# First attention of an audio tower on one core: probabilities turned by a transpose, row sums applied to the value sums, convolution taps in later slots

## Chip, cores and metric

One NeuronCore of a Trainium2 chip runs the whole program in one launch. The time is the device time in microseconds (us) of that core; lower is better. All data are fp32 except the stacked parts of queries and keys, which are bf16.

## What is computed

A batch of 16 sequences of 750 steps and 192 channels passes five layers with residual sums. The change is in the second one. The first makes `h` (375 steps, 192 channels):

```python
h = depthwise_conv(x, K=7) + b; h = relu(pointwise(h)); h = maxpool(h, 2)
y = real(fft2(h)); h = layernorm(y) * gamma + beta            # token mixing
```

and the first attention (12 heads of 16 channels, N = 375) reads its layernorm:

```python
attn = einsum('bhnd,bhmd->bhnm', q, k) * scale + pos_bias      # bias by clipped distance
attn = softmax(attn, axis=-1)
out = einsum('bhnm,bhmd->bnhd', attn, v).reshape(B, N, C)
h = h + out @ proj_w.T + proj_b
```

Behind it come a mixture of 16 experts with capacity routing and a shared expert, a second attention with normalised values, and a mixture of 8 experts.

## The kernel before, in words

`phase1` does token mixing, the first attention, and the gate and shared expert of the first mixture; phases 2 to 5 do the rest and share the PSUM banks and nothing else that the change touches. There are no tiles placed by a planner: each engine (`block.tensor` is PE, `block.scalar` ACT, `block.vector` DVE, `block.gpsimd` POOL, `block.sync` the DMA queue SP) has its program written out by hand and waits for semaphores (`wait_ge`, or `ge`, which leaves out waits for zero).

`run` (L243) calls `body` for rounds -2 to 16. In round b the attention of batch b runs (`attn`), the tail of batch b-1's attention with its projection, gate and shared expert (`post`), the token mixing and q, k, v of batch b+1 (`pre`), and the convolution of batch b+2 (`conv`). Round 14 and later have no `conv`, round 15 and later no `pre`.

A round has 36 slots (`UNITS`), one per unit, which is one head with 125 of its 375 queries. Units are ordered so that 12 of them (`GU`) are one group: four heads (`QUAD`), three query tiles. Three groups (`NG`) make a batch. `units(r, slot, lag)` (L261) says which unit a step with a lag handles in a slot. For unit u in slot u:
- PE `scores` (L404): one bf16 matmul, 96 stacked rows, into one of three banks. DVE `add` (L639): adds the bias (negated) and takes the row minimum, behind a memset (L787).
- ACT `exps` (L524), lag 1: exp with the row's maximum as bias into `prob`, a ring of six, with the row's sum into `psum_row`.
- DVE `invert` (L652), lag 1: reciprocal of that sum, `prec`. POOL `spread` (L354), lag 1: the identity times `prec`, a diagonal matrix `diag`.
- PE `turn` (L413), lag 5: `prob` (125 x 375) times `diag` in three matmuls of 125 x 125, so `psT` is the transpose of the normalised probabilities. ACT `leave` (L533) copies it to `pT`.
- PE `values` (L423), lag 7, each fourth slot: the value sums of four heads, 12 matmuls of 32 columns (one head in each 32 rows), into `psO`. DVE `read_o` (L771), lag 8: once per group (slots 19, 31 and 7 of the next round) copies `psO` to `oT`, transposed value sums with four heads of 32 rows (16 used) and 375 queries.

Around that, jobs (L446) named in `POST_SLOT` and `PRE_SLOT` are each put in a slot: pointwise conv (`pw`), DFT (`dfa`, `dfb`), transposes of the layernorm (`xt`, `x1t`), `q`, `k`, `v`, projection (`pj`), `gate`, shared expert (`sg`, `su`, `sd`). PE does a slot's scores, values, turn, then its jobs. Each job writes one of two banks of `psM`; `BANK` gives them out in turn in the order of the slots, and a job waits until the job before it in its bank has been emptied (`before`, L118), by ACT for names in `ON_ACT` in the same slot, by DVE one slot later. `q` and `k` are split in three bf16 parts: first by ACT (L589), the rest by DVE (L742), second part by ACT two slots later, third by POOL (L366); then they go through DRAM (`qk`, L314 to L319) into `qst` and `kst`, for which the next batch's slot 0 waits.

The DVE chain of token mixing is: `fold` (slot 6, before `dfa0`), `unfold` and statistics (13), `scaled` (14), statistics (15), `norm` (16), before PE's `xt0` (slot 17); POOL takes the reciprocal root (`rstd`, L348) in between. `tap` (L659) is one of 12 convolution steps on DVE over 750 elements, with a drain, placed by `TAP_SLOT`: slots 5, 7 to 12, 20, 22, 23, 25 and 33. The last one releases `pw00` of slot 0 in the next round and the load of the next input. ACT does the first step of each half (`first_tap`, slots 4 and 6) and the relu before the fold (slots 3 and 5).

DVE in a slot does: add, jobs to empty, `read_o`, the statistics of `post`, the tap, the chain of `pre`, then `invert` last:

```python
                    if r.conv and s in TAP_SLOT:
                        tap(r.b + 2, TAP_SLOT.index(s))
```

Of the kernel before, what the change touches and what calls it, by code (L numbers as in the profile page):

```python
# [11 lines left out]
ALU = mybir.AluOpType  # L12
# [6 lines left out]
S = S_IN // 2  # L19
# [6 lines left out]
TT = 125  # L26
# [40 lines left out]
def clear(nc, sems):  # L67
# [14 lines left out]

POST_SLOT = {
    "pj0": 9, "pj1": 13, "pj2": 15, "x1t0": 20, "x1t1": 21, "gate": 24,
    "sg0": 26, "su0": 27, "sg1": 28, "su1": 29, "sct": 29, "sg2": 30, "su2": 31,
# [6 lines left out]
}  # L92
SLOT = {**POST_SLOT, **PRE_SLOT}
ORDER = sorted(SLOT, key=lambda name: SLOT[name])
# [3 lines left out]

ON_ACT = {"dfa0", "dfa1", "dfb0", "dfb1", "dfb2", "xt0", "xt1", "x1t0", "x1t1", "gate", "v0", "v1", "v2"}

TAP_SLOT = [5, 7, 8, 9, 10, 11, 12, 20, 22, 23, 25, 33]


class Round:
# [6 lines left out]

    def has(self, name):
        return self.post if name in POST_SLOT else self.pre

    def batch(self, name):
        return self.b - 1 if name in POST_SLOT else self.b + 1

# [14 lines left out]
def phase1(nc, d, psS, psT, psO, psM, rounds=B):  # L132

    with ExitStack() as ctx:
# [60 lines left out]
        prob = sb("prob", [TT, RING, S])  # L195
        psum_row = sb("psum_row", [TT, RING])
        prec = sb("prec", [TT, RING])
        diag = sb("diag", [TT, RING, TT])
        pT = sb("pT", [TT, PT_RING, NT, TT])
# [24 lines left out]
        t_ready, av_done = sem("t_ready"), sem("av_done")  # L224
        rec_done, diag_done, pt_done = sem("rec_done"), sem("diag_done"), sem("pt_done")
        part1_done, part2_done, part3_done = (sem(n) for n in ("part1_done", "part2_done", "part3_done"))
# [109 lines left out]
        def _(pool):  # L336
# [16 lines left out]

            def spread(b, u, par):  # L354

                n = b * UNITS + u
                pool.wait_ge(rec_done, n + 1)
                ge(pool, t_ready, n - RING + 1)
                pool.tensor_tensor(diag[:, u % RING], ident[0:TT, 0:TT], prec[:, u % RING:u % RING + 1].broadcast_to([TT, TT]),  # L359
                                   ALU.mult).then_inc(diag_done, 1)  # L360

# [6 lines left out]
            def body(r):  # L368
                for s in range(UNITS):
                    at = units(r, s, 1)  # L370
                    if at is not None:
                        spread(*at)
                    if r.pre:
# [26 lines left out]
        def _(pe):  # L400
# [12 lines left out]
            def turn(b, u, par):  # L413
                n = b * UNITS + u
                ge(pe, pt_done, n - 1)
                pe.wait_ge(exp_done, n + 1)
                pe.wait_ge(diag_done, n + 1)
                for kt in range(NT):
                    mm = pe.matmul(psT[0:TT, u % 2, kt * 128:kt * 128 + TT], prob[:, u % RING, kt * TT:(kt + 1) * TT],  # L419
                                   diag[:, u % RING], start=True, stop=True)  # L420
                mm.then_inc(t_ready, 1)
# [24 lines left out]
            def job(r, name):  # L446
# [40 lines left out]
                elif kind == "pj":  # L487
                    if n == 0:
                        pe.wait_ge(o_read, NG * (b + 1))
                    mm = by_halves(bank[0:TT, 0:D], lambda k: oT[:, k, tt], lambda k: wpj[:, k, :], NG)  # L490
                elif name == "gate":
                    pe.wait_ge(done["x1t0"], b + 1)
# [30 lines left out]
        def _(act):  # L523
            def exps(b, u, par):  # L524
                n = b * UNITS + u
                ge(act, t_ready, n - RING + 1)
                ge(act, rec_done, n - RING + 1)
                act.wait_ge(add_done, n + 1)

                act.activation(prob[:, u % RING, :], added[:, u % 3, :], ACT.Exp, bias=nmax[:, u % 3:u % 3 + 1],  # L530
                               scale=-1.0, accum_out=psum_row[:, u % RING:u % RING + 1]).then_inc(exp_done, 1)

# [20 lines left out]
            def empty(r, name):  # L553
# [18 lines left out]
                elif kind in ("xt", "x1t"):  # L572
                    dst, last = {"xt": (xnT, "v2"), "x1t": (x1T, "su2")}[kind]
                    ge(act, ready[last], b)
                    i = act.copy(dst[:, n, :], bank[0:DH, 0:S])
                elif name == "gate":
                    ge(act, sc_done, b)
                    i = act.activation(esc[:].rearrange("p t e -> p (t e)"), bank[0:TT, 0:NT * EXP], ACT.Exp, scale=-1.0)
# [57 lines left out]
        def _(dve):  # L636
# [15 lines left out]
            def invert(b, u, par):  # L652

                n = b * UNITS + u
                dve.wait_ge(exp_done, n + 1)
                ge(dve, diag_done, n - RING + 1)
                dve.reciprocal(prec[:, u % RING:u % RING + 1], psum_row[:, u % RING:u % RING + 1]).then_inc(rec_done, 1)  # L657

# [112 lines left out]
            def read_o(b, g, par):  # L771

                dve.wait_ge(av_done, b * (UNITS // QUAD) + (g + 1) * NT)
                if g == 0:
                    ge(dve, ready["pj2"], b)
                dve.tensor_copy(oT[:, g, :], psO[:, 0, 0:S]).then_inc(o_read, 1)

            def body(r):
                for s in range(UNITS):
# [34 lines left out]
                    if r.pre:  # L814
# [12 lines left out]
                        if s == 16:  # L827
                            dve.wait_ge(rs2_done, b + 1)
                            ge(dve, ready["xt1"], b)
                            norm(lambda t: xn[:, t, :], lambda t: h[:, t, :], mv2, rs2, xn_done)  # L830
                    at = units(r, s, 1)
                    if at is not None:
                        invert(*at)
# [1299 lines left out]
```

## Time and profile before

| | us |
|---|---|
| median of 3 runs | 3174.04 |
| lowest, highest | 3171.32, 3207.24 |
| the profiled execution | 3169.51 |
| its span in the trace | 3167.6 |
| busy in the span: PE | 2624.8 (83%) |
| PE weight loads, beside PE | 2008.3 (63%) |
| DVE | 1552.1 (49%) |
| ACT | 1205.5 (38%) |
| POOL | 1121.1 (35%) |

A row of busy time says how long an engine worked, not what it was worth: the shares are means over five phases. Times inside the trace count from the start of the span; the durations below are those of the profiled execution, which took 1.9 us more than its span. Mean granted clock over the span: 0.91 of full. In the rows, "[0.78 <-X]" is idle time of the engine before the instruction and what ended it, "x6" merges neighbours; matmul records are pipelined, so the spacing of starts says more than a record's own length. An fp32 matmul leaves two records.

### The profile page before, as it was taken

To read this page: it belongs to the slowest core of one execution; us is meant where nothing else is said; L and a number is where in the kernel's file an instruction comes from. 1 tells how busy PE (TensorE), PEld (TensorE's weight loads), DVE (VectorE), ACT (ScalarE), POOL (GpSimd) and SP (SyncE) were. 2 spreads that over 40 slices of the span, in tenths; PEclk is the share of its full clock that TensorE was granted. 3 is DMA by queue.
4 is the path that set the end of the run, shared out by engine and by line. 5 is a ranking of instruction groups with operands and counts; after the bars stand their busy time and mean duration, and the time that the engine had idled before them with its cause. 6 is when DMAs were issued, how large, how long until landed. Compare 5 with 4: busy or idle time off the path is not lost. (4 is left out here: it accounts for less than half of the span.)

```text
span 3167.6 us, 64327 instructions
## 1 busy us (share of the span) xinstructions
PE 2624.8 (83%) x19796; PEld 2008.3 (63%) x19797; DVE 1552.1 (49%) x5608; ACT 1205.5 (38%) x3167; POOL 1121.1 (35%) x1663
## 2 busy tenths in 40 slices
PE   2689989899999999962369999999868888767998
PEld 1467777777777777751345566566546666657998
DVE  3566666666666666536712222222236666641221
ACT  1355656666656665620511111111124444431111
POOL 0222222222222222300725554445255666641222
PEclk7689999999999999985679999999979999978999
DMA  2222222222222222200023333333210000015664
GB/s 97 46 41 50 50 51 50 51 50 51 50 51 50 51 50 42 42 24 0 1 64 76 76 76 72 72 74 85 77 18 24 28 31 27 27 37 162 174 172 130
DMA packets 137060, 189.89 MB, mean 60 GB/s; under 512 B 48732, under 2 KB 108981, under 8 KB 136512
## 3 DMA queue, kind: packets, MB, share of 16 engines
q1 hardware_dynamic: 79909, 146.42, 20.0%
q0 software_dynamic: 54848, 33.49, 5.6%
q10 hardware_dynamic: 2008, 6.53, 0.6%
q8 instruction: 126, 2.06, 0.3%
q14 instruction: 169, 1.38, 0.1%
HBM read 137.03 MB, written 49.93 MB: 59 GB/s over the span
## 5 line engine op out<-in xcount | busy, mean ns | idle before, releaser
L359 POOL TENSOR_TENSOR diag<-ident,prec 125x125 f32<-125x125 f32 x576 | 226.0, 393 | 935.1 <-DVE prec L657 857.3
L419 PE MATMUL psT<-diag,prob 125*125 125x125 f32 x3456 | 493.9, 280 | 6.0 <-ACT pT L538 5.9
L419 PEld LDWEIGHTS psT<-diag,prob 125*125 125x125 f32 x3456 | 448.7, 191 | 73.7 <-issue 58.7
L530 ACT ACTIVATE prob<-added,nmax 125x375 f32<-125x375 f32 x576 | 350.1, 608 | 136.8 <-DVE nmax L643 123.7
L538 ACT COPY pT<-psT 125x375 f32<-125x375 f32 x576 | 266.9, 463 | 250.5 <-PE psT L419 248.5
L1260 ACT ACTIVATE sg_sb<-psS 128x375 f32<-128x375 f32 x192 | 92.9, 484 | 593.9 <-PE psT L1223 593.9
L643 DVE CUSTOM_DVE_ANT_0 added<-psS,rel 125x375 f32<-125x375 f32 x384 | 209.6, 546 | 212.6 <-issue 176.8
L1283 DVE TENSOR_TENSOR hid<-sg_sb,psT 128x375 f32<-128x375 f32 x192 | 104.9, 546 | 345.6 <-ACT sg_sb L1260 345.6
L666 DVE SCALAR_TENSOR_TENSOR conv<-xin,wdw,conv 96x750 f32<-96x750 f32 x192 | 199.6, 1039 | 37.9 <-ACT conv L544 36.4
L1170 POOL DMA_INDIRECT h_dram<-yo,idx x96 | 192.0, 2000 | 28.2 <-issue 28.2
L1235 PE MATMUL psM<-wd_sb,hid 128*125 128x192 f32 x1152 | 190.2, 326 | 0.0
L1235 PEld LDWEIGHTS psM<-wd_sb,hid 128*125 128x125 f32 x1152 | 187.1, 188 | 0.5 <-issue 0.5
L1219 PE MATMUL psS<-xgA,wg_sb 128*128 128x375 f32 x384 | 172.2, 530 | 0.6 <-DVE xgB L1275 0.6
L1222 PE MATMUL psS<-xgB,wgu_sb 64*128 64x375 f32 x384 | 172.5, 529 | 0.0
L1223 PE MATMUL psT<-xgA,wgu_sb 64*128 64x375 f32 x384 | 172.5, 529 | 0.0
L410 PE MATMUL psS<-kst,qst 96*125 96x375 bf16 x384 | 128.7, 335 | 33.9 <-DMA kst<-qk_dram 28.2
L1221 PE MATMUL psT<-xgB,wu_sb 128*128 128x375 f32 x384 | 152.8, 479 | 0.0
L643 DVE CUSTOM_DVE_ANT_0 added<-psO,rel 125x375 f32<-125x375 f32 x192 | 104.9, 546 | 91.9 <-issue 91.8
L436 PE MATMUL psO<-pT,va 125*32 125x125 f32 x3456 | 132.0, 289 | 0.7 <-ACT pT L538 0.6
L1151 POOL DMA_INDIRECT xg<-x_dram,idx x96 | 118.0, 1230 | 33.9 <-issue 33.9
L1938 PE MATMUL psO<-wo_sb,hT 128*128 x672 | 121.1, 330 | 6.4 <-ACT hT L1966 4.4
L443 PE MATMUL psM<-conv,wpw 96*96 96x376 f32 (+1 forms) x256 | 97.2, 506 | 34.3 <-DVEq L668 34.3
(306 smaller groups left out, 5413.9 us busy)
## 6 DMA issues: line engine op xcount, KB each, us to landing
wi<-in_wi_dram SPq DMA_DIRECT2D x56, 576.0 KB, 4.7
qk_dram<-qkp SPq DMA_DIRECT2D x32, 421.9 KB, 3.9
qst<-qk_dram SPq DMA_DIRECT2D x96, 140.6 KB, 7.1
kst<-qk_dram SPq DMA_DIRECT2D x96, 140.6 KB, 7.8
xr<-xs_dram SPq DMA_DIRECT2D x56, 194.0 KB, 4.1
wd_sb<-in_wd_dram SPq DMA_DIRECT2D x16, 576.0 KB, 7.3
xin<-in_x_dram SPq DMA_DIRECT2D x16, 567.0 KB, 6.8
wg_sb<-in_wg_dram SPq DMA_DIRECT2D x16, 384.0 KB, 3.8
```

What stands on the lines that cost most here:

```text
L359: pool.tensor_tensor(diag[:, u % RING], ident[0:TT, 0:TT], prec[:, u % RING:u % RING + 1].broadcast_to([TT, TT]), ALU.mult).then_inc(diag_ ...
L419: mm = pe.matmul(psT[0:TT, u % 2, kt * 128:kt * 128 + TT], prob[:, u % RING, kt * TT:(kt + 1) * TT], diag[:, u % RING], start=True, stop=True)
L530: act.activation(prob[:, u % RING, :], added[:, u % 3, :], ACT.Exp, bias=nmax[:, u % 3:u % 3 + 1], scale=-1.0, accum_out=psum_row[:, u % R ...
L538: act.copy(pT[:, u % PT_RING], turned_bank(u)).then_inc(pt_done, 1)
L643: dve.tensor_tensor_reduce(out=added[:, u % 3, :], in0=score_bank(u), in1=rel[:, hh, lo:lo + S], scale=1.0, scalar=3.0e38, op0=ALU.add, op ...
L666: dve.scalar_tensor_tensor(out=conv[:, half, :], in0=x, scalar=w, in1=conv[:, half, :], op0=ALU.mult, op1=ALU.add)
L1170: pool.indirect_dma_start(out=d["h3"].rearrange("b s c -> (b s) c"), out_offset=bass.IndirectOffsetOnAxis(ap=idx[:, par, j:j + 1], axis=0) ...
L1219: pe.matmul(psS[:, k, 0:HT], wg[:, par, fs], xgA[:, ts], start=True, stop=False)
L1221: pe.matmul(psT[:, k, 0:HT], wu[:, par, fs], xgB[:, ts], start=True, stop=False)
L1222: pe.matmul(psS[:, k, 0:HT], wgu[KB:KA, par, fs], xgB[KB:KA, ts], start=False, stop=True)
L1223: mm = pe.matmul(psT[:, k, 0:HT], wgu[0:KB, par, fs], xgA[0:KB, ts], start=False, stop=True)
L1235: mm = pe.matmul(psM[0:TT, j % 2, 0:D], hid[:, f, j * TT:(j + 1) * TT], wd[:, par, f, :], start=(f == 0), stop=(f == NF - 1))
```

## The change

Probabilities are turned as they are, by PE's transpose of `prob` against the identity, and `diag` and `spread` go. The sums of all 36 units are kept (`psum_row`, `prec` of 36 columns). Once per group DVE inverts 12 sums at once (slots 13, 25 and 1 of the next round), POOL `widen` writes each reciprocal over 32 columns (`wide`, 125 x 384; slots 14, 26, 2), PE turns `wide` in three transposes of 128 columns (jobs `rb0`, `rb1`, `rb2`, slots 16, 28 and 4), ACT copies the result to `recT`, and `read_o` multiplies `psO` by `recT` where it copied. The three jobs join the alternation of the two banks, as `ORDER` and `BANK` are made from the slots. The twelve taps move to slots 19 to 27, 29, 31 and 32.

```diff
--- before.py
+++ after.py
@@ -81,6 +81,7 @@
 
 
 POST_SLOT = {
+    "rb2": 4,
     "pj0": 9, "pj1": 13, "pj2": 15, "x1t0": 20, "x1t1": 21, "gate": 24,
     "sg0": 26, "su0": 27, "sg1": 28, "su1": 29, "sct": 29, "sg2": 30, "su2": 31,
     "sd0": 33, "sd1": 34, "sd2": 34,
@@ -90,15 +91,16 @@
     "dfb0": 10, "dfb1": 11, "dfb2": 12, "xt0": 17, "xt1": 17,
     "q0": 18, "k0": 19, "q1": 20, "k1": 21, "v0": 22, "v1": 23, "v2": 25,
 }
-SLOT = {**POST_SLOT, **PRE_SLOT}
+HERE_SLOT = {"rb0": 16, "rb1": 28}
+SLOT = {**POST_SLOT, **PRE_SLOT, **HERE_SLOT}
 ORDER = sorted(SLOT, key=lambda name: SLOT[name])
 BANK = {name: n % 2 for n, name in enumerate(ORDER)}
 
 SPLIT = ["q0", "k0", "q1", "k1"]
 
-ON_ACT = {"dfa0", "dfa1", "dfb0", "dfb1", "dfb2", "xt0", "xt1", "x1t0", "x1t1", "gate", "v0", "v1", "v2"}
-
-TAP_SLOT = [5, 7, 8, 9, 10, 11, 12, 20, 22, 23, 25, 33]
+ON_ACT = {"rb0", "rb1", "rb2", "dfa0", "dfa1", "dfb0", "dfb1", "dfb2", "xt0", "xt1", "x1t0", "x1t1", "gate", "v0", "v1", "v2"}
+
+TAP_SLOT = [19, 20, 21, 22, 23, 24, 25, 26, 27, 29, 31, 32]
 
 
 class Round:
@@ -110,9 +112,13 @@
         self.pre, self.post, self.conv, self.prev = pre, post, conv, prev
 
     def has(self, name):
+        if name in HERE_SLOT:
+            return self.attn
         return self.post if name in POST_SLOT else self.pre
 
     def batch(self, name):
+        if name in HERE_SLOT:
+            return self.b
         return self.b - 1 if name in POST_SLOT else self.b + 1
 
     def before(self, name):
@@ -193,9 +199,10 @@
         added = sb("added", [TT, 3, S])
         nmax = sb("nmax", [TT, 3])
         prob = sb("prob", [TT, RING, S])
-        psum_row = sb("psum_row", [TT, RING])
-        prec = sb("prec", [TT, RING])
-        diag = sb("diag", [TT, RING, TT])
+        psum_row = sb("psum_row", [TT, UNITS])
+        prec = sb("prec", [TT, UNITS])
+        wide = sb("wide", [TT, GU * VP])
+        recT = sb("recT", [128, S])
         pT = sb("pT", [TT, PT_RING, NT, TT])
 
         oT = sb("oT", [128, NG, S])
@@ -222,7 +229,7 @@
         done = {j: sem(f"{j}_done") for j in ORDER}
         s_ready, add_done, exp_done = sem("s_ready"), sem("add_done"), sem("exp_done")
         t_ready, av_done = sem("t_ready"), sem("av_done")
-        rec_done, diag_done, pt_done = sem("rec_done"), sem("diag_done"), sem("pt_done")
+        rec_done, wide_done, pt_done = sem("rec_done"), sem("wide_done"), sem("pt_done")
         part1_done, part2_done, part3_done = (sem(n) for n in ("part1_done", "part2_done", "part3_done"))
         out_qk, ld_qk = sem("out_qk"), sem("ld_qk")
         tap0_done, conv_done, relu_done = sem("tap0_done"), sem("conv_done"), sem("relu_done")
@@ -351,13 +358,17 @@
                 pool.drain()
                 return pool.tensor_tensor(rs[:], rs[:], mhalf[0:TT, :], ALU.pow)
 
-            def spread(b, u, par):
-
-                n = b * UNITS + u
-                pool.wait_ge(rec_done, n + 1)
-                ge(pool, t_ready, n - RING + 1)
-                pool.tensor_tensor(diag[:, u % RING], ident[0:TT, 0:TT], prec[:, u % RING:u % RING + 1].broadcast_to([TT, TT]),
-                                   ALU.mult).then_inc(diag_done, 1)
+            def widen(b, u, par):
+
+                g = u // GU
+                pool.wait_ge(rec_done, NG * b + g + 1)
+                if g == 0:
+                    ge(pool, ready[f"rb{NG - 1}"], b)
+                else:
+                    pool.wait_ge(ready[f"rb{g - 1}"], b + 1)
+                pool.tensor_tensor(wide[:].rearrange("p (u e) -> p u e", e=VP),
+                                   zero[0:TT, 0:GU * VP].rearrange("p (u e) -> p u e", e=VP),
+                                   prec[:, g * GU:(g + 1) * GU].unsqueeze(2).broadcast_to([TT, GU, VP]), ALU.add).then_inc(wide_done, 1)
 
             def last_part(r, name):
                 b, par, m = r.b + 1, 1 - r.par, SPLIT.index(name)
@@ -367,9 +378,9 @@
 
             def body(r):
                 for s in range(UNITS):
-                    at = units(r, s, 1)
-                    if at is not None:
-                        spread(*at)
+                    at = units(r, s, 3)
+                    if at is not None and at[1] % GU == GU - 1:
+                        widen(*at)
                     if r.pre:
                         for name in SPLIT:
                             if SLOT[name] == s - 2:
@@ -414,10 +425,9 @@
                 n = b * UNITS + u
                 ge(pe, pt_done, n - 1)
                 pe.wait_ge(exp_done, n + 1)
-                pe.wait_ge(diag_done, n + 1)
                 for kt in range(NT):
-                    mm = pe.matmul(psT[0:TT, u % 2, kt * 128:kt * 128 + TT], prob[:, u % RING, kt * TT:(kt + 1) * TT],
-                                   diag[:, u % RING], start=True, stop=True)
+                    mm = pe.transpose(psT[0:TT, u % 2, kt * 128:kt * 128 + TT], prob[:, u % RING, kt * TT:(kt + 1) * TT],
+                                      ident[0:TT, 0:TT])
                 mm.then_inc(t_ready, 1)
 
             def values(b, u, par):
@@ -488,6 +498,11 @@
                     if n == 0:
                         pe.wait_ge(o_read, NG * (b + 1))
                     mm = by_halves(bank[0:TT, 0:D], lambda k: oT[:, k, tt], lambda k: wpj[:, k, :], NG)
+                elif kind == "rb":
+                    pe.wait_ge(wide_done, NG * b + n + 1)
+                    for qt in range(NT):
+                        mm = pe.transpose(bank[:, qt * TT:(qt + 1) * TT], wide[:, qt * QUAD * VP:(qt + 1) * QUAD * VP],
+                                          ident[0:TT, 0:TT])
                 elif name == "gate":
                     pe.wait_ge(done["x1t0"], b + 1)
                     pe.wait_ge(done["x1t1"], b + 1)
@@ -524,11 +539,12 @@
             def exps(b, u, par):
                 n = b * UNITS + u
                 ge(act, t_ready, n - RING + 1)
-                ge(act, rec_done, n - RING + 1)
+                if u % GU == 0:
+                    ge(act, rec_done, NG * (b - 1) + u // GU + 1)
                 act.wait_ge(add_done, n + 1)
 
                 act.activation(prob[:, u % RING, :], added[:, u % 3, :], ACT.Exp, bias=nmax[:, u % 3:u % 3 + 1],
-                               scale=-1.0, accum_out=psum_row[:, u % RING:u % RING + 1]).then_inc(exp_done, 1)
+                               scale=-1.0, accum_out=psum_row[:, u:u + 1]).then_inc(exp_done, 1)
 
             def leave(b, u, par):
 
@@ -573,6 +589,9 @@
                     dst, last = {"xt": (xnT, "v2"), "x1t": (x1T, "su2")}[kind]
                     ge(act, ready[last], b)
                     i = act.copy(dst[:, n, :], bank[0:DH, 0:S])
+                elif kind == "rb":
+                    ge(act, o_read, NG * b + n)
+                    i = act.copy(recT[:], bank[:, 0:S])
                 elif name == "gate":
                     ge(act, sc_done, b)
                     i = act.activation(esc[:].rearrange("p t e -> p (t e)"), bank[0:TT, 0:NT * EXP], ACT.Exp, scale=-1.0)
@@ -651,10 +670,10 @@
 
             def invert(b, u, par):
 
-                n = b * UNITS + u
-                dve.wait_ge(exp_done, n + 1)
-                ge(dve, diag_done, n - RING + 1)
-                dve.reciprocal(prec[:, u % RING:u % RING + 1], psum_row[:, u % RING:u % RING + 1]).then_inc(rec_done, 1)
+                g = u // GU
+                dve.wait_ge(exp_done, b * UNITS + u + 1)
+                ge(dve, wide_done, NG * (b - 1) + g + 1)
+                dve.reciprocal(prec[:, g * GU:(g + 1) * GU], psum_row[:, g * GU:(g + 1) * GU]).then_inc(rec_done, 1)
 
             def tap(b, n):
 
@@ -773,7 +792,8 @@
                 dve.wait_ge(av_done, b * (UNITS // QUAD) + (g + 1) * NT)
                 if g == 0:
                     ge(dve, ready["pj2"], b)
-                dve.tensor_copy(oT[:, g, :], psO[:, 0, 0:S]).then_inc(o_read, 1)
+                dve.wait_ge(done[f"rb{g}"], b + 1)
+                dve.tensor_tensor(oT[:, g, :], psO[:, 0, 0:S], recT[:], ALU.mult).then_inc(o_read, 1)
 
             def body(r):
                 for s in range(UNITS):
@@ -828,8 +848,8 @@
                             dve.wait_ge(rs2_done, b + 1)
                             ge(dve, ready["xt1"], b)
                             norm(lambda t: xn[:, t, :], lambda t: h[:, t, :], mv2, rs2, xn_done)
-                    at = units(r, s, 1)
-                    if at is not None:
+                    at = units(r, s, 2)
+                    if at is not None and at[1] % GU == GU - 1:
                         invert(*at)
             run(dve, body)
         blocks.close()
```

## Rows read from the trace of the kernel before

**Rows 1.** The page: granted clock of TensorE in 40 slices, in tenths.

```profile
PEclk7689999999999999985679999999979999978999
```

**Rows 2.** Windows view, one whole round (length, then busy us of each engine).

```profile
673.36:754.22 80.86, 73.09 (x642) 58.68 (x640) 55.66 (x222) 49.53 (x140) 22.17 (x48) 0.98 0.27 49
```

**Rows 3.** Groups by line: turn, copy; then the taps by source; then `hb`.

```profile
L419 PE MATMUL psT<-diag,prob 125*125 125x125 f32 x3456 | 493.9, 280 | 6.0 <-ACT pT L538 5.9
...
L538 ACT COPY pT<-psT 125x375 f32<-125x375 f32 x576 | 266.9, 463 | 250.5 <-PE psT L419 248.5
...
L666 DVE SCALAR_TENSOR_TENSOR conv<-xin,wdw,conv x192: 985/993/2896, 21.4 to 1234.3; 96x750 f32<-96x750 f32 x192
...
L394 POOL TENSOR_TENSOR hb<-h,pjb 125x576 f32<-125x576 f32 x16 | 22.5, 1405 | 0.0
```

**Rows 4.** Timeline (start, us, engine, line): a turn, and transposes of three.

```profile
718.13 0.82 PE L419 MATMUL psT<-diag,prob 125*125 125x125 f32 x6
...
718.78 0.48 PE L477 MATMUL psM<-ident,xrow 125*96 125x125 f32 x3
...
740.26 0.48 PE L500 MATMUL psM<-ident,xrow 125*16 125x125 f32 x3
...
740.58 0.32 PE L410 MATMUL psS<-kst,qst 96*125 96x375 bf16 x1
```

**Rows 5.** Timeline: slot 35 and the start of the next round.

```profile
672.55 0.33 PE L410 MATMUL psO<-kst,qst 96*125 96x375 bf16 x1
...
673.38 0.61 DVE L768 TENSOR_TENSOR h<-psM,h 125x192 f32<-125x192 f32 x2
...
674.18 1.43 PE L443 MATMUL psM<-conv,wpw 96*96 96x376 f32 x4
```

**Rows 6.** Timeline: scores of slot 4, relu, fold, `dfa0`.

```profile
682.64 0.32 PE L410 MATMUL psS<-kst,qst 96*125 96x375 bf16 x1
...
685.94 0.61 ACT L551 ACTIVATE hT<-pooled,bpw 96x375 f32<-96x375 f32 x1
...
686.99 0.16 DVE L686 COPY hev<-hT 96x2 f32<-96x2 f32 x1
...
688.23 0.54 PE L443 MATMUL psM<-dftd,hev 96*94 96x97 f32 x4 [1.19 <-DVEq L689]
```

**Rows 7.** Timeline: scores of slot 12 to the transposes of `y`.

```profile
696.52 0.33 PE L410 MATMUL psS<-kst,qst 96*125 96x375 bf16 x1
...
700.79 0.45 DVE L696 TENSOR_TENSOR y<-y,yq 125x285 f32<-125x285 f32 x1
...
708.09 0.39 POOL L359 TENSOR_TENSOR diag<-ident,prec 125x125 f32<-125x125 f32 x1 [1.31 <-DVE prec L657]
...
710.76 1.46 PE L477 MATMUL psM<-ident,y 125*96 125x125 f32 x6 [4.94 <-DVE y L703]
```

**Rows 8.** Timeline: slots 19 and 20 on PE and DVE.

```profile
715.90 0.32 PE L410 MATMUL psS<-kst,qst 96*125 96x375 bf16 x1
...
717.97 0.32 PE L410 MATMUL psO<-kst,qst 96*125 96x375 bf16 x1
...
718.34 0.54 DVE L643 CUSTOM_DVE_ANT_0 added<-psO,rel 125x375 f32<-125x375 f32 x1 [0.55 <-issue]
...
718.81 0.54 DVE L742 SCALAR_TENSOR_TENSOR rest<-psM,qkp 96x375 f32<-96x375 f32 x1
...
719.27 0.99 DVE L666 SCALAR_TENSOR_TENSOR conv<-xin,wdw,conv 96x750 f32<-96x750 f32 x1
...
719.40 1.50 PE L443 MATMUL psM<-xnT,wq 96*96 96x375 f32 x4
...
720.40 0.16 DVE L657 RECIPROCAL prec<-psum_row 125x1 f32<-125x1 f32 x1
```

**Rows 9.** Timeline: `sd0` of slot 33 and the scores of slot 35.

```profile
747.35 1.14 PE L443 MATMUL psM<-wsd,hs 128*125 128x192 f32 x6
...
752.07 0.33 PE L410 MATMUL psO<-kst,qst 96*125 96x375 bf16 x1
```

## The prediction

> **What bounds the kernel now.** I read the page first: of 3167.6 us of span PE is busy 83% (the table above), and its granted clock is near full through the first 18 of 40 slices [rows 1]. The change touches only the first attention, which fills 109 to 1390 us: 16 rounds of 36 slots, one unit of attention in each slot. The rest of the span is taken as unchanged. The windows view of one whole round (673.36 to 754.22, 80.9 us) has PE busy 73.1, DVE 55.7, ACT 49.5, POOL 22.2 [rows 2]. Thirteen rounds (1 to 13) look like that one. PE is the bound by share. I then read the round's timeline slot by slot, since what a saving on PE is worth depends on which wait comes next.
>
> **The turn itself.** Each unit has six PE records for `psT` (three fp32 matmuls, two records each: 3456 in 576 units) [rows 3]. In the timeline a turn runs from 718.13 to 718.78, 0.65 us. The transposes already in the kernel have one record each: three of them, with the same 125 moving columns, run from 740.26 to 740.58, 0.32 us [rows 4]. Those load fewer stationary columns (16, and 96 at 718.78) than the new ones (125); since the three at 718.78 take the same 0.48 us with 96 columns as those at 740.26 with 16, I take 0.32. Bounds: no saving at all (0.65) and 0.32. So PE is freed of 0.33 us per slot, 11.9 us per round. Three `rb` jobs of three transposes cost 3 x 0.32 = 1.0 us. If PE alone were the bound: 10.9 us per round, 175 us in 16.
>
> **Going through the round.** Now what waits last in each stretch; "S", "T", "P" are the starts of the scores of slots 4, 12 and 19.
>
> Slots 35 and 0. With 37 jobs instead of 34 on two banks the parity of the alternation changes: `pw00` now follows `sd2` on the same bank, not `sd1`. DVE must empty `sd1` and `sd2` first. The scores of slot 35 start at 672.55; behind them and the add the two empties begin at 673.38 and end at 673.99 [rows 5], so `pw00` can start 1.5 us after the scores; today it starts 1.63 after (674.18). The two turns save 0.66, of which about 0.1 is left.
>
> Slots 1 to 3: DVE and ACT have room. Gain 3 x 0.33 = 1.0.
>
> Slots 4 to 7: PE waits at `dfa0` for the fold, today 5.59 us after S (682.64 to 688.23) [rows 6]. This chain is ACT's: leave, first tap, exp, leave, then the relu at 685.94, S+3.30. ACT's leave comes 0.33 earlier, but `rb2`'s copy is put before the first tap; at the 0.46 us of ACT's other copies [rows 3], of which I take 0.40 start to start, the relu starts at S+3.37. On DVE the tap of slot 5 and a reciprocal are gone, so the fold follows the relu at once (S+4.04); fold to `dfa0` takes 1.24 (686.99 to 688.23). `dfa0` at S+5.28: gain 0.3, not 1.0.
>
> Slots 8 to 11: PE bound, no taps on DVE any more. Gain 4 x 0.33 = 1.3.
>
> Slots 12 to 17: PE waits 4.94 us for the DVE chain that ends in the norm. From T (696.52) the first transposes of `y` start at T+14.24 (710.76), and the unfold at T+4.27 (700.79) because DVE was behind with its taps [rows 7]. Without them it can start when ACT has emptied `dfb2`: one turn less in slot 12 brings PE to that point 0.33 earlier, and with the add of slot 13 in front I get T+2.17. The chain behind it (9.97 us) loses 0.54: a reciprocal, and the POOL operation on `diag` at 708.09, behind which the second rstd stood. New start of the transposes: T+11.6, gain 2.6. `rb0` (slot 16) waits for the widening: group 0's reciprocals stand at the end of DVE's slot 13 (T+4.6), POOL then does the first rstd (1.2 us, as the second one from 708.44 to 709.62) and the widening (estimated at 0.94 from the 1.40 us of 576 elements, for 384 [rows 3]; bounds 0.4 and 1.4), done at T+6.8. PE gets there at T+6.2: 0.6 us inside a stall that lasts to T+11.6 anyway. The stall shrinks to some 4 us, so I leave the low clock that follows it as it is.
>
> Rest of slots 17 and 18: one turn, 0.3. Sum from slot 1 to the start of slot 19: 1.0 + 0.3 + 1.3 + 2.6 + 0.3 = 5.5, and with 0.1 of slot 0, 5.6 us.
>
> **Slots 19 to 35: where the gain ends.** Here DVE's loads are, start to start: add 0.47 (0.51 with its memset), an empty 0.46, a tap with its drain 1.13 (719.27 to 720.40) [rows 8]. All twelve taps now stand in slots 19 to 32, where before there were four (20, 22, 23, 25) and one in 33. P is 715.90.
> - Slot 19: add, `q0`'s rest, read of `oT`, tap: DVE is free at P+2.92. Add of slot 20, then `k0`'s rest is done at P+3.97; `q1` shares its bank and starts at P+4.02. Today P+3.50 (719.40), itself waiting 0.38. PE has saved two turns and lost 0.5.
> - Slot 21: from its scores to `k1` the same 1.43 us as today, DVE's add and rest setting it. Scores of slot 22 at P+8.14, today P+7.62.
> - Slots 22 to 25: PE gains 0.33 each, scores of slot 26 at P+14.3 (today P+15.06). DVE falls behind: taps in each slot, and in slot 24 it waits for `gate`'s exp (PE's end of slot 24 at P+13.1, +0.4) and then does its own two operations (0.6) and a tap; it ends slot 25 at P+17.1.
> - Slots 26 to 28: DVE 1.64, 2.10 and 0.97. `sg1` waits 0.5 us for its bank. `rb1`, in the other bank, waits 1.0 for `su0` to be emptied.
> - Slot 29: `rb1` shifts the parity, so `su1` follows `sg1` in one bank, only 0.8 us of PE work apart, and needs DVE's add and gate product in between: 0.9 us of wait.
> - Slots 31 to 33: add, product, read of `oT`, tap (2.5), then add, product (1.0): `sd0` can start at P+31.8 to P+32.3. Today P+31.45 (747.35) [rows 9].
> Behind that PE is bound again to slot 35, and gains 0.33 in 33 to 34. I get `pw00` of the next round at about P+38.2. Today slot 35 starts at P+36.2 (752.07) [rows 9], so `pw00` at P+37.8. So 17 turns saved (5.6 us) are eaten by `rb1` (0.3) and by waits for DVE (5.7): net loss 0.4. POOL's last parts in slots 20 to 23 overlap taps, but DVE idles behind these taps (for the scores, for `gate`) and absorbs it. The xin load is issued behind `sd2`'s store as now, and the new last tap is a slot earlier; its landing has over 1 us of room.
>
> Net per full round 5.6 - 0.4 = 5.2 us.
>
> **Edits costed at nothing.** POOL loses 36 operations of 0.39 us and gains three widenings per round; it was 27% busy, and what waits for it (rstd, last parts) comes a little earlier. ACT is held in slot 16 by `rb0`'s copy until T+7.3, but its next exp needs the add of slot 16, which comes behind the norm chain's statistics, at T+9.4. `oT`'s read becomes a product from PSUM; the products from PSUM (`rest`, 0.54 us at 718.81 [rows 8]) last as long as today's copy, and the range up to a tap's 0.99 for it would cost 0.45 in slots 19 and 31. DVE loses 36 reciprocals of 0.16 and gains three. What PE's turn waited for through `diag` falls away, but PE waited for `exp` or `pT` only by fractions of a us.
>
> **Sum.** Rounds 1 to 13: 13 x 5.2 = 68. Round 0: 5 (its end waits for the DMA of `kst`, whose chain starts at `k1`). Round 14 has no taps: its fold and norm chains waited less before, its second half stalls less: 6.5. Round 15 has no taps and no DFT chain, but ACT (an exp and a copy, 0.96 us per slot) becomes the bound where there are no jobs: 8.5. Tail: 1. The start before 109 us: taps filled idle time of DVE and the end of it is the wait for `kst`: 0. Together 89 us. The profiled execution took 3169.5 us (span 3167.6 and 1.9 around it), 4.5 less than the median 3174.0: 3169.5 - 89 + 4.5 = 3085 us, 2.8% less. Two per cent (down to 3110.6) is about what a measurement here can tell from no change.
>
> **Rivals.**
> 1. PE stays the bound everywhere: my bank waits in slots 19 to 35 are not there. For it: PE 73 of 81 us, and DVE at 55.7 falls by reciprocals. Against it: `q1` waits for DVE already. 3169.5 - 175 + 4.5 = 2999 us. Chance 0.15.
> 2. DVE's backlog is larger than I draw it, as its taps now stand one per slot beside POOL's operations (the longest tap took 2.9 us where the median is 0.99 [rows 3]), and costs 2.5 us per round more than I take: 89 - 13 x 2.5 = 56, so 3118 us; with 5 us more per round, 3151. Chance 0.18.
> 3. Slower: the clock. Today it falls to 1.2 GHz around the stall of slot 17 (the six transposes behind it, 1.46 us, against 0.48 for three at full clock [rows 4, 7]) and comes back under matmuls. After the change a third of PE's records are transposes, and stalls of 0.5 to 2 us are sown over slots 7 and 19 to 33. If that keeps the clock at 1.2 GHz, PE's work doubles. Slower by 2% needs 152 us against my forecast, 9.5 us per round, that is 9.5 us of full-clock work done at half. With half of the round's some 61 us at the low level, 30 us x 16 more: 3570 us. Against it: transposes of slots 20 and 21 run at full clock among matmuls, and the long jobs stay matmuls. Chance 0.06.
> 4. The transpose costs what the matmul did: then only DVE's relief is left, 2.3 us per round in slots 12 to 17, less the three new jobs and the same losses later: within 1% of 3174. Rows 4 speak against it. Chance 0.04.
>
> The Trainium skill bears on rival 3. Its page "TensorE: Matmul & The Clock Gate", Part 4 (PE-mode transpose), says that a transpose-mode matmul does not count as activity for the clock as an ordinary one does. By that rule the turns would stop holding the clock up, and the result would be rival 3's, in full or in part; the trace of before has too few transposes in a row at full clock to settle it.
>
> **Chances.** Forecast 0.57 (its own range 3045 to 3120), rivals 0.15, 0.18, 0.06, 0.04. Faster by over 2%: nearly all of the forecast (0.54), rival 1 and a quarter of rival 2: 0.73. Same: 0.20. Slower: 0.07. The range runs from just above rival 1 to the middle of rival 2: 3005 to 3150.
>
> **What would show it.** In the profile after: three records per turn, 0.32 us; rounds near 75.7 us; the unfold some 2 us nearer to slot 12; PE idle about 4 us before the transposes of `y`; PE waits for DVE `rest` (over 1 us before `q1`), for `ga` before `su1`, for `hs` before `sd0`, none of which stands in today's rows beyond 0.4. I am wrong if slots 19 to 35 take clearly less than 37 us (rival 1), if taps are longer than 1.0 us in the mean (rival 2), or if the granted clock of a round is under 0.9 (rival 3).

## The result, and the profile after

The changed kernel takes 3185.9 us in the median of 18 runs, the kernel before 3168.8 us in 18 runs; the ratio is 1.005 with a 95% interval of 1.0026 to 1.0073. The forecast was 3085 us. The profiled execution (3163.8 us, span 3162.0) is the lowest of its 18, and its mean granted clock (0.900) is the highest of them (the others have 0.878 to 0.894). So it shows where time went better than how much, and rather understates the changed kernel's time at the low clock.

The page after: busy time and instructions of the engines, the granted clock in 40 slices, and three groups of instructions.

```profile
PE 2513.6 (79%) x18212; PEld 1860.4 (59%) x18213; DVE 1533.0 (48%) x5080; ACT 1214.3 (38%) x3215; POOL 940.4 (30%) x1135
...
PEclk8699989899999998985679999999979999878999
...
L429 PE MATMUL psT<-ident,prob 125*125 125x125 f32 x1728 | 311.0, 290 | 8.5 <-ACT pT L554 8.3
...
L685 DVE SCALAR_TENSOR_TENSOR conv<-xin,wdw,conv 96x750 f32<-96x750 f32 x192 | 227.9, 1187 | 23.1 <-ACT conv L560 21.7
...
L369 POOL TENSOR_TENSOR wide<-zero,prec 125x384 f32<-125x384 f32 x48 | 42.9, 894 | 485.6 <-DVE prec L676 485.6
```

The turn is what it was said to be: 1728 records where there were 3456 [rows 3], and PE is busy 111 us less. The taps are not: 1187 ns in the mean, and the clock's row has three eights between the sixth slice and the sixteenth, where before there were only nines [rows 1]. The windows view of 900 us in the middle of the attention (length, busy us of PE, PE's loads, DVE, ACT, POOL, then granted clock) says both again, first before, then after:

```profile
300.00:1200.00 900.00, 814.75 (x7069) 654.34 (x7070) 612.26 (x2424) 543.71 (x1539) 242.65 (x525) 0.96 0.27 49
```

```profile
300.00:1200.00 900.00, 742.59 (x5896) 554.77 (x5894) 590.24 (x2003) 542.69 (x1554) 116.38 (x152) 0.92 0.27 48
```

PE has 72 us less to do, but the rounds pass no faster, and the granted clock is 0.92 for 0.96: since the level is either 1.2 or 2.4 GHz, a mean of 0.92 is 16% of the time at 1.2 GHz, against 8%.

For all kernels here the table gives means over rounds 3 to 13: the round (spacing of the scores of slot 0 in the timeline), PE's idle time, and the time at 1.2 GHz from the clock's records. Half of the time at 1.2 GHz is lost, where PE works. "Slots 19 to next 0" includes slot 0 of the next round.

| kernel | round us | PE idle | at 1.2 GHz | slots 1 to 18 | slots 19 to next 0 | ratio (95%) |
|---|---|---|---|---|---|---|
| before | 81.0 | 7.3 | 5.9 | 41.2 | 39.8 | 1 |
| after | 82.5 | 14.4 | 14.3 | 36.5 | 46.0 | 1.005 (1.003 to 1.007) |
| e1 taps back | 77.0 | 11.7 | 9.9 | 39.5 | 37.5 | 0.979 (0.974 to 0.984) |
| e2 taps only | 80.1 | 6.3 | 4.0 | 38.6 | 41.4 | 0.996 (0.993 to 0.999) |
| e3 old banks | 81.3 | 13.8 | 14.0 | 37.0 | 44.3 | 0.996 (0.993 to 1.000) |
| e4 `hb` late | 78.4 | 13.3 | 8.1 | 36.2 | 42.2 | 0.986 (0.980 to 0.992) |
| e5 turn by matmul | 82.4 | 7.6 | 3.7 | 38.7 | 43.6 | 1.007 (1.005 to 1.010) |
| e6 each transpose twice | 82.6 | 7.6 | 4.0 | 39.0 | 43.6 | 1.005 (1.003 to 1.008) |
| e7 taps spread | 75.7 | 10.2 | 9.3 | 37.9 | 37.8 | 0.970 (0.965 to 0.976) |
| e8 and first taps later | 74.2 | 10.0 | 6.2 | 36.4 | 37.7 | 0.966 (0.960 to 0.971) |
| e9 e8, `hb` back | 74.2 | 10.0 | 6.2 | 36.4 | 37.7 | 0.966 (0.964 to 0.968) |
| e10 e8, tap 26 to 29 | 73.2 | 9.1 | 6.8 | 36.3 | 36.9 | 0.964 (0.963 to 0.966) |
| e11 e8, turn by matmul | 78.5 | 4.4 | 3.7 | 38.3 | 40.2 | 0.991 (0.988 to 0.994) |

The change gains 4.7 us in slots 1 to 18 and loses 6.2 in the rest: 1.5 us per round, 17 in the eleven rounds 3 to 13. That the span of the profiled execution is 5.6 us shorter all the same has other sources: 3.4 us before round 0, 3.2 in rounds 0 to 2, 9.3 in rounds 14 and 15 (forecast 15), and 6.5 behind the last scores, where the later phases, which the change does not touch, took 8.4 us less in this execution.

The start of the fold's stretch, the answer to [rows 6]: `dfa0` stands 5.22 us behind the scores of slot 4.

```profile
685.25 0.32 PE L421 MATMUL psS<-kst,qst 96*125 96x375 bf16 x1
...
690.47 0.54 PE L453 MATMUL psM<-dftd,hev 96*94 96x97 f32 x4 [1.15 <-DVEq L708]
```

The timeline after, from the scores of slot 11 (PE, 696.11) and slot 12 (697.45) to the transposes of `y`, the answer to [rows 7]:

```profile
696.11 0.33 PE L421 MATMUL psO<-kst,qst 96*125 96x375 bf16 x1
...
697.45 0.33 PE L421 MATMUL psS<-kst,qst 96*125 96x375 bf16 x1
...
699.63 0.45 DVE L715 TENSOR_TENSOR y<-y,yq 125x285 f32<-125x285 f32 x1
...
702.82 1.64 DVE L729 SCALAR_TENSOR_TENSOR y<-y,mv,gam 125x192 f32<-125x192 f32 x3
...
703.20 1.04 POOL L369 TENSOR_TENSOR wide<-zero,prec 125x384 f32<-125x384 f32 x1
...
704.30 0.54 PE L504 MATMUL psM<-ident,wide 125*128 125x125 f32 x3 [0.47 <-POOL wide L369]
...
709.76 1.39 PE L487 MATMUL psM<-ident,y 125*96 125x125 f32 x6 [4.42 <-DVE y L722]
```

The unfold stands 2.18 us behind the scores of slot 12, as forecast (2.17), and the transposes 12.31 behind, where 11.6 was forecast and 14.24 measured before. The missing 0.7 us is in the rows at 702.82: DVE's first half of `scaled`, 1.07 us before, takes 1.64 while POOL's widening runs beside it. The widening is done and `rb0` released after 0.47 us of PE idle, inside the stall, as said.

The second half, the answer to [rows 8]: slots 19 (714.69) to 22 (724.98).

```profile
714.69 0.32 PE L421 MATMUL psS<-kst,qst 96*125 96x375 bf16 x1
...
717.72 0.55 DVE L662 CUSTOM_DVE_ANT_0 added<-psO,rel 125x375 f32<-125x375 f32 x1
...
718.55 0.85 POOL L377 TENSOR_TENSOR qkp<-rest,qkp 96x375 bf16<-96x375 f32 x1 [6.02 <-ACT qkp L614]
718.82 2.73 DVE L685 SCALAR_TENSOR_TENSOR conv<-xin,wdw,conv 96x750 f32<-96x750 f32 x1
...
718.96 1.50 PE L453 MATMUL psM<-xnT,wq 96*96 96x375 f32 x4 [1.55 <-DVE rest L761]
...
719.36 1.39 POOL L405 TENSOR_TENSOR hb<-h,pjb 125x576 f32<-125x576 f32 x1
...
720.30 0.32 PE L421 MATMUL psS<-kst,qst 96*125 96x375 bf16 x1
...
720.79 0.48 PE L487 MATMUL psM<-ident,xrow 125*96 125x125 f32 x3
...
721.84 0.55 DVE L662 CUSTOM_DVE_ANT_0 added<-psS,rel 125x375 f32<-125x375 f32 x1
...
722.91 2.28 PE L453 MATMUL psM<-xnT,wk 96*96 96x375 f32 x4 [1.64 <-DVE rest L761]
...
724.98 0.52 PE L421 MATMUL psS<-kst,qst 96*125 96x375 bf16 x1
```

`q1` starts 4.27 us behind the scores of slot 19, 1.55 of them waiting for DVE's rest (forecast P+4.02). What follows was not forecast: the tap of slot 20 starts 0.27 us behind POOL's last part of `q0`, POOL goes straight on to `hb`, and the tap takes 2.73 us instead of 0.99. The add of slot 21 comes that much later, `k1` waits 1.64 us, and its matmuls already run at 1.2 GHz (2.28 us where [rows 8] has 1.50 for four). Eight slots later PE waits for a late DVE again, this time without `hb`: for `sg1`, `rb1` and `su1`. The four matmuls of `su1` take 2.87 us:

```profile
740.31 0.68 PE L504 MATMUL psM<-ident,wide 125*128 125x125 f32 x3 [0.75 <-DVE hs L784]
...
740.78 0.52 PE L421 MATMUL psO<-kst,qst 96*125 96x375 bf16 x1
...
742.41 2.87 PE L453 MATMUL psM<-x1T,wsu 96*128 96x375 f32 x4 [0.48 <-DVE ga L778]
```

### The profile page after: what moved, and what is told of

The parts are those of the page before. It is cut to its first block and busy times, and to the rows that moved or that the text cites. A ratio compares the mean times of both kernels' runs of the same rounds, so it can differ in the third digit from the quotient of the medians.

```text
span 3162.0 us, 58341 instructions
## 1 busy us (share of the span) xinstructions
PE 2513.6 (79%) x18212; PEld 1860.4 (59%) x18213; DVE 1533.0 (48%) x5080; ACT 1214.3 (38%) x3215; POOL 940.4 (30%) x1135
## 5 line engine op out<-in xcount | busy, mean ns | idle before, releaser
L429 PE MATMUL psT<-ident,prob 125*125 125x125 f32 x1728 | 311.0, 290 | 8.5 <-ACT pT L554 8.3
L429 PEld LDWEIGHTS psT<-ident,prob 125*125 125x125 f32 x1728 | 264.8, 195 | 79.7 <-issue 52.6
L685 DVE SCALAR_TENSOR_TENSOR conv<-xin,wdw,conv 96x750 f32<-96x750 f32 x192 | 227.9, 1187 | 23.1 <-ACT conv L560 21.7
L369 POOL TENSOR_TENSOR wide<-zero,prec 125x384 f32<-125x384 f32 x48 | 42.9, 894 | 485.6 <-DVE prec L676 485.6
L357 POOL TENSOR_TENSOR rs<-mv,epst 125x3 f32<-125x3 f32 x48 | 9.4, 196 | 497.8 <-DVE mv L698 497.8
L446 PE MATMUL psO<-pT,va 125*32 125x125 f32 x3456 | 144.5, 308 | 2.1 <-ACT pT L554 2.1
L446 PEld LDWEIGHTS psO<-pT,va 125*32 125x32 f32 x3456 | 99.4, 123 | 54.3 <-issue 39.9
```

The source lines that it names most:

```text
L429: mm = pe.transpose(psT[0:TT, u % 2, kt * 128:kt * 128 + TT], prob[:, u % RING, kt * TT:(kt + 1) * TT], ident[0:TT, 0:TT])
L446: mm = pe.matmul(psO[VP * j:VP * (j + 1), 0, qt * TT:(qt + 1) * TT], va[:, par, kt, QUAD * g + j, :], pT[:, (u - QUAD + 1 + j) % PT_RING, ...
L685: dve.scalar_tensor_tensor(out=conv[:, half, :], in0=x, scalar=w, in1=conv[:, half, :], op0=ALU.mult, op1=ALU.add)
```

## Experiments

Three questions were open: whether the taps' new places or something else took the gain; whether the tap is stretched by POOL's `hb`; and why the clock falls. For the last there are two theories. A: the low clock follows PE's waits, whatever PE executes. B: transposes do not hold the clock up as matmuls do.

**Taps back (e1) and taps alone (e2).** e1 is the changed kernel with the old list, e2 the kernel before with the new one.

```diff
-TAP_SLOT = [19, 20, 21, 22, 23, 24, 25, 26, 27, 29, 31, 32]
+TAP_SLOT = [5, 7, 8, 9, 10, 11, 12, 20, 22, 23, 25, 33]
```

> The changed kernel with the taps back in their old slots. Theory A (the loss sits in the taps' new slots: DVE waits, a tap beside POOL's hb, and a low clock that follows these stalls): slot 21 back to about 2.8 us, low clock back from 14.3 to 6 to 8 us per round, rounds near 75 to 76 us, total 85 to 95 us under the kernel before (ratio 0.970 to 0.974). Theory B (transposes themselves let the clock fall): low clock stays above 12 us per round, rounds 79 us or more, ratio 0.985 or more.

> The kernel before with only the taps moved. Theory A: the norm chain starts earlier (slots 12 to 17 shorter by about 2 us) but DVE, which still does the reciprocals, is late in slots 19 to 33 and collides with POOL at the tap of slot 20: rounds 83 us or more, low clock above 9 us per round without a single turn by transpose, ratio 1.01 to 1.03. Theory B: matmuls hold the clock, low clock stays at 6 us per round, ratio 0.98 to 1.005.

e1 gives 0.979: the taps' new places cost the changed kernel 5.5 us per round (82.5 to 77.0), slot 21 is back at 2.8 us, the low clock down to 9.9 us, between what the two theories wanted. It misses its mark (0.970 to 0.974); one cause is that DVE, again late with its taps, inverts late: `rb0` makes PE wait 2.1 us in slot 16, before the stall of slot 17. e2 misses on the other side: I expected 1.01 to 1.03 and it is 0.996, inside theory B's mark, with 4.0 us at 1.2 GHz where B had 6. So e1 and e2 leave the two theories open. e2 gains 2.6 us in slots 1 to 18 and loses 1.7 behind. In its timeline `hb` meets a tap too, the one of slot 21, which takes 1.95 us; but there the turns are longer, and the matmuls of `k1` start as that tap does:

```profile
789.59 1.40 POOL L394 TENSOR_TENSOR hb<-h,pjb 125x576 f32<-125x576 f32 x1
...
789.84 1.95 DVE L666 SCALAR_TENSOR_TENSOR conv<-xin,wdw,conv 96x750 f32<-96x750 f32 x1
...
789.97 1.50 PE L443 MATMUL psM<-xnT,wk 96*96 96x375 f32 x4
```

So neither part alone is a loss, and together they are. What e2 lacks of the changed kernel is the `rb` jobs with their banks and the short turns; e5 below separates the two.

**Old banks (e3).**

```diff
-BANK = {name: n % 2 for n, name in enumerate(ORDER)}
+BANK = {name: n % 2 for n, name in enumerate(x for x in ORDER if not x.startswith("rb"))}
+BANK.update(rb2=0, rb0=0, rb1=1)
```

> The changed kernel, with the banks of all old jobs as before and the three new jobs put into bank 0, 0 and 1. Theory A: PE's waits at sg1 to rb1 stay (DVE is late), the wait of su1 for ga (0.56 us) and of pw00 for sd2 (0.25 to 0.5) go: 0.8 to 1.5 us per round with some low clock less, ratio to the kernel before 0.985 to 0.998. If the parity does not matter, the ratio stays at 1.005.

1.2 us per round: the wait of `su1` for `ga` falls from 0.56 to 0.05 us, `sg1`'s and `rb1`'s stay at 1.8 together. The banks are a part of the loss, of the size expected.

**`hb` moved (e4) and moved back (e9).**

```diff
-                        if s == 20:
+                        if s == 34:
                             ge(pool, done["pj2"], b - 1)
```

> The changed kernel, with POOL's hb moved from slot 20 to slot 34, where DVE has no tap. Theory A: the tap of slot 20 falls from 2.9 to about 1.5 to 1.9 us (the last part of q0 still beside it), k1 starts about 1 us earlier, and with a shorter stall the low clock of slots 21 and 22 shrinks: 1 to 2.5 us per round, ratio 0.99 to 1.0. If the tap's length is not POOL's doing, it stays 2.9 us and the ratio 1.005.

The timeline of slot 20 in e4: POOL's last part, the tap, the scores of slot 21, and `k1`.

```profile
774.76 0.85 POOL L377 TENSOR_TENSOR qkp<-rest,qkp 96x375 bf16<-96x375 f32 x1 [6.12 <-ACT qkp L614]
774.86 1.54 DVE L685 SCALAR_TENSOR_TENSOR conv<-xin,wdw,conv 96x750 f32<-96x750 f32 x1
...
776.34 0.32 PE L421 MATMUL psS<-kst,qst 96*125 96x375 bf16 x1
...
777.77 1.50 PE L453 MATMUL psM<-xnT,wk 96*96 96x375 f32 x4 [0.46 <-DVE rest L761]
```

The tap takes 1.54 us, with only the last part beside it, `k1` waits 0.46, and the low clock of slots 21 and 22 is gone altogether. That is 4.1 us per round, more than I expected, for moving one operation of 1.4 us on an engine that is idle most of the time: PE idles 1.1 us less, and 6.2 us less at 1.2 GHz give back 3.1. (POOL has nothing to wait for in slots 27 to 34, so it does `hb` right behind the widening of slot 26. A slot in POOL's program is a place in an order and no time.)

> e8_first_tap with POOL's hb back in slot 20, where no tap stands any more. If the collision of two operations is what cost 4 us per round in the changed kernel (my reading), hb is harmless here: rounds within 0.5 us of e8_first_tap's 74.2, ratio 0.965 to 0.968. If hb in slot 20 costs by itself (what waits for POOL), rounds 76 us or more and ratio 0.98 or more.

e9 has no tap in slots 20 and 21, and `hb` in slot 20 costs nothing there: the same 74.2 us. It is the meeting of the two, and not `hb` in that slot, that cost 4 us.

**Does a transpose hold the clock up? (e5, e6).** Both take PE 0.65 us per turn, one by matmuls, one by transposes.

```diff
-                    mm = pe.transpose(psT[0:TT, u % 2, kt * 128:kt * 128 + TT], prob[:, u % RING, kt * TT:(kt + 1) * TT],
-                                      ident[0:TT, 0:TT])
+                    mm = pe.matmul(psT[0:TT, u % 2, kt * 128:kt * 128 + TT], prob[:, u % RING, kt * TT:(kt + 1) * TT],
+                                   ident[0:TT, 0:TT], start=True, stop=True)
```

```diff
-                for kt in range(NT):
+                for kt in (0, 0, 1, 1, 2, 2):
                     mm = pe.transpose(psT[0:TT, u % 2, kt * 128:kt * 128 + TT], prob[:, u % RING, kt * TT:(kt + 1) * TT],
                                       ident[0:TT, 0:TT])
```

> The changed kernel with each turn as three fp32 matmuls against the identity (six records, 0.65 us) instead of three transposes. For reading beside e6_turn_twice, which takes PE for the same time. Theory A (idle time lets the clock fall, whatever the instruction): low clock of both alike, about 8 to 11 us per round, rounds within 1 us of each other. Theory B (a transpose does not hold the clock up): this one has some 6 us per round of low clock, as the kernel before, and the other 12 us or more.

> The changed kernel with each transpose of a turn issued twice (six records, 0.65 us, same output). Theory A: like e5_turn_matmul in low clock and in round, within 1 us. Theory B: at least 5 us per round more low clock than e5_turn_matmul and rounds 2.5 us or more longer.

The windows view of 900 us, e5 and then e6:

```profile
300.00:1200.00 900.00, 819.15 (x7068) 656.12 (x7068) 568.29 (x1993) 544.81 (x1551) 123.56 (x149) 0.97 0.27 48
```

```profile
300.00:1200.00 900.00, 819.41 (x7083) 656.56 (x7085) 567.51 (x1988) 544.16 (x1551) 123.63 (x149) 0.97 0.27 48
```

0.97 in both, and PE busy alike to 0.3 us. Theory B falls. Both have less time at 1.2 GHz (3.7 and 4.0 us) than I expected for A. It is also less than before (5.9), though PE idles about as long (7.6 and 7.3 us): before, 5.3 us of that stand in the one stall of slot 17, in e5 and e6 3.7.

e5 also completes a row of steps: 81.0 us per round before, 80.1 with the taps moved (e2), 82.4 with the new jobs, the widening and the banks in place of `diag` and its reciprocals (e5), 82.5 with the short turns on top (after). The short turns take 11.9 us of work off PE and bring nothing here: PE idles 6.8 us more (14.4 for 7.6) and spends 10.6 us more at 1.2 GHz, of which half is lost.

Over the table the time at 1.2 GHz goes mostly with PE's idle time. It is no simple function of it: e4 idles nearly as long as the changed kernel (13.3 against 14.4 us) with half the low clock, since its idle time is spread differently.

**A better place for the taps (e7, e8, e10).** e7 has e3's banks, e4's `hb`, and taps where PE has more to do than DVE; e8 moves ACT's first taps behind the relu that the fold waits for; e10 moves one tap more. The remarks behind # stand in no kernel.

```diff
+TAP_SLOT = [7, 8, 9, 10, 22, 23, 24, 25, 26, 30, 33, 34]        # e7, e8; e10: 29 for 26
-                    if r.conv and s in (4, 6):
-                        first_tap(r.b + 2, s // 2 - 2)
+                    if r.conv and s in (5, 7):                  # e8, e10
+                        first_tap(r.b + 2, (s - 5) // 2)
```

> The changed kernel with hb in slot 34, old banks kept, and the taps in slots 7 to 10, 22 to 26, 30, 33 and 34, where PE has more to do than DVE. Theory A: the waits of slots 28, 29 and 33 (3.8 us per round with the low clock behind them) go, unfold is not late; rounds 73.5 to 75 us against 81.0, ratio 0.963 to 0.97. Theory B: as PE's share of transposes is the same as in the changed kernel, low clock stays above 12 us and the ratio above 0.98.

> As e7_spread, with ACT's first taps in slots 5 and 7, behind the relu for which the fold waits, instead of 4 and 6. If that relu sets dfa0's start (my reading), slot 7 shortens by 0.7 to 1.0 us and the ratio is 0.003 to 0.005 under that of e7_spread; if DVE's adds set it, no change.

> e8_first_tap with the tap of slot 26 moved to slot 29. If DVE's lateness sets PE's 1.1 us of wait in slot 28, the wait falls to 0.3 or less and the round by 0.7 to 1.5 us, ratio 0.955 to 0.962; if it is the bank of rb1, slot 28 stays 3.4 us and the ratio 0.9655.

e7: 0.970, at the edge of what was expected, and 75.7 us per round, just outside (73.5 to 75); `sg1` still waits 1.1 us in slot 28. e8: slot 7 falls from 3.26 to 2.28 us, as the reading of [rows 6] has it; the ratio falls as expected too, but the two intervals overlap. e10: the wait of slot 28 goes from 1.10 to 0, so it was DVE's lateness. The round of the profiled execution falls by 1.0 us, but that execution (3034.6 us) is the lowest of its five by 17 us; the ratio, 0.964 (0.963 to 0.966), misses the 0.955 to 0.962 that I wrote and is not distinct from e8's. e10 beats both kernels: 3055.9 us in the median against 3168.7.

**What the transpose is worth (e11).** e8 with e5's turn.

> e8_first_tap with each turn as three fp32 matmuls against the identity (0.65 us) instead of transposes (0.32 us): what the transpose itself is worth once DVE and POOL are out of its way. If PE is the bound in some 26 of 36 slots: 8 to 9.5 us per round more, about 83 us, ratio 0.995 to 1.01. If DVE is still the bound: under 4 us per round, ratio under 0.985.

78.5 against 74.2 us: the transpose is worth 4.4 us per round there, between the two marks, half of what I expected with PE as the bound, and 37% of the 11.9 that it takes off PE. Slots 1 to 18 give 1.9 of it, slots 19 on 2.5. PE idles 10.0 us instead of 4.4: 5.6 us of what the turns save are waited out, 1.1 each at `sg1` and before the transposes of `y`, 0.9 at `dfa0`, the rest in pieces of 0.1 to 0.5, `rb0`, `q1`, `k1` and `sd0` among them. Another 1.2 are lost with the 2.5 us more at 1.2 GHz.

## Why the prediction was wrong, point by point

- **The turn (0.65 to 0.32 us), the three new jobs, PE's saving: right** in the records and in each slot that PE alone bounds (slots 1 to 3: 1.74 us from 2.07).
- **Slots 4 to 7: right.** `dfa0` at S+5.22 (forecast 5.28), and e8 shows that ACT's order sets it.
- **Slots 12 to 17: right in its mechanism, 0.7 us short.** The estimate of the widening was good (0.89 us in the mean, forecast 0.94), but I costed it as hidden because PE did not wait for it. It cost through DVE, beside which it ran. "I leave the low clock that follows it as it is", said of this stall, was right: 5.9 us at 1.2 GHz in slots 17 and 18 before, 5.3 after. In all, slots 1 to 18 are shorter by 4.7 us in the mean of the rounds and 5.3 in the median, with low clock in slots 8 and 9 in some of them; forecast 5.5.
- **Slots 19 to 35: wrong, and this decides.** Forecast was a loss of 0.4 us per round, measured 6.2. Two steps failed. The first is the sentence that POOL's last parts overlap taps and DVE absorbs it. It left out `hb`, which stands in the same slot of POOL's program right behind the last part of `q0`: the overlap is 2 us and not 0.9, and takes the tap past the scores of slot 21; `k1` waits 1.7 us in the mean, 0.5 without that meeting (e4). e4 gives 3.8 us of this half back by that alone (46.0 to 42.2), the low clock behind it included.
- **The second failed step: the low clock behind the new waits, put at nothing.** The sum has 5.7 us of waits for DVE in slots 19 to 35 and no term for the clock in them. PE's idle time in this half rose by 7.0 us (0.8 to 7.8), 1.3 above forecast, which is about the part of `k1`. Time at 1.2 GHz rose from none to 8.4 us, all of it in slots 21 to 30, so 4.2 us of PE's work were lost: the larger part of the 5.8 us that the forecast missed. In e4 it is 2.5 us.
- **The other 2.0 us of this half** are in slots 28 to 30. The waits there were forecast well in their sum and not one by one: `sg1` 0.5, `rb1` 1.0 and `su1` 0.9 us, measured 1.1, 0.75 and 0.56 (e4: 1.1, 0.75 and 0.67). What came on top is the low clock, 5.0 us in these slots after, 2.5 in e4, so 1.2 us lost in e4; no run separates the rest. e10's empty slot 26 for DVE takes `sg1`'s wait away.
- **Rival 3** had the symptom and the wrong cause: the low clock, 5.9 us per round before and 14.3 after, follows the new waits, and e5 and e6 show that it does not depend on whether a turn is transposes or matmuls. Its premise that a third of PE's records are transposes was a misreading: 132 of 540 in a round, a quarter. Its mark, the clock under 0.9 in a round, was met in three of the rounds 3 to 13 (0.878, 0.878, 0.896; the lowest before is 0.958) and not in their mean (0.91). Its price, half of a round at 1.2 GHz, was not reached: it is a sixth.
- **The rule of the Trainium skill** ("TensorE: Matmul & The Clock Gate", Part 4, PE-mode transpose: such a matmul does not count as activity as others do) is not borne out in this kernel: 0.97 in e5 and in e6. No run here has transposes alone.
- **Rivals 1 and 4** are out: slots 19 to next 0 took 46.0 us, not clearly less than 37, and a turn takes 0.32 us.
- **Rival 2** (taps longer, DVE late) was the nearest to what came, and its mark, a mean over 1.0 us, was met with 1187 ns. I priced it at 2.5 to 5 us per round, which left the kernel faster than before; slots 19 to 35 took, with the clock behind them, 5.8 more than the forecast. The row that could have sized it was in the trace of before: the taps' longest, 2896 ns [rows 3], stands beside the last part and `hb` of round -1:

```profile
78.41 0.85 POOL L366 TENSOR_TENSOR qkp<-rest,qkp 96x375 bf16<-96x375 f32 x1 [9.52 <-ACT qkp L595]
78.51 2.90 DVE L666 SCALAR_TENSOR_TENSOR conv<-xin,wdw,conv 96x750 f32<-96x750 f32 x1
79.22 1.40 POOL L394 TENSOR_TENSOR hb<-h,pjb 125x576 f32<-125x576 f32 x1
```

## What to carry to other kernels

When work moves to other slots, list what every other engine does in those slots, those that are "mostly idle" too, and price two elementwise operations on DVE and POOL that meet, with all operands in SBUF, as if they ran one behind the other. A shorter operation on the bound engine is worth only what the next wait leaves: here the same transpose was worth nothing in one placement of twelve taps and 4.4 us per round in another. And new waits on TensorE are paid twice when the clock falls behind them: in e4 PE idles 1.1 us less per round, and the round is 4.1 us shorter.

## What the hardware showed that was not expected

- A tap on DVE (fp32, all operands in SBUF) and an elementwise operation of POOL nearly exclude each other: 2.73 us beside 1.93 us of POOL's remaining work, 1.54 beside 0.75, 0.99 alone. POOL's operations kept their length there (0.85 and 1.39 us). When the tap came first, as that of slot 26 in e8, 0.38 us ahead of `hb` and beside the end of the widening, it took 1.22 and `hb` 2.10 us. DVE's adds, which read PSUM, lasted 0.55 us beside POOL's work.
- At equal PE time, transposes and fp32 matmuls left the granted clock alike (0.97), with 7.6 us of idle time per round in both.
